# Row maxima of an attention kernel: their DMA is issued by GpSimd on its own queue

**Profile.** One profiled execution on the slowest core, in us unless ns is written; L12 is line 12 of the kernel. 1 busy time (PEld: TensorE's weight loads), 2 busy tenths in 40 slices (PEclk: granted clock), 3 DMA queues, 4 the chain that ended last, 5 costly groups with the idle time before them and its releaser, 6 DMA issues. The chain is left out here.

```text
span 687.4 us, 16878 instructions
## 1 busy us (share of the span) xinstructions
PE 581.0 (85%) x4924; PEld 415.8 (60%) x4925; DVE 436.7 (64%) x1734; ACT 365.5 (53%) x821; POOL 262.4 (38%) x379
## 2 busy tenths in 40 slices
PE   4369999999979999999999993569999999999910
PEld 1125555555444465555555542469999999999910
DVE  5776978779775787788788765724444444444328
ACT  1025765657654665666666550235555555555533
POOL 5040233324322322323221301047777667767510
PEclk9657999999997997999999997679999999999975
DMA  5576043061340340440610003801111111111267
GB/s 162 164 219 151 16 117 86 27 144 37 88 117 4 78 114 14 99 105 9 149 49 2 17 3 88 293 24 48 46 49 46 46 46 50 46 42 50 42 170 208
DMA packets 38924, 56.11 MB, mean 82 GB/s; under 512 B 7096, under 2 KB 30648, under 8 KB 37728
## 3 DMA queue, kind: packets, MB, share of 16 engines
q1 hardware_dynamic: 30096, 43.95, 24.6%
q0 software_dynamic: 4544, 9.32, 4.6%
q10 hardware_dynamic: 4224, 2.10, 1.0%
HBM read 39.79 MB, written 15.16 MB: 80 GB/s over the span
## 5 line engine op out<-in xcount | busy, mean ns | idle before, releaser
L940 DVE CUSTOM_DVE_ANT_0 masked_s<-s_ps,mask_s 128x256 bf16<-128x256 f32 (+3 forms) x512 | 224.8, 485 | 74.8 <-PE s_ps L1183 66.5
L660 ACT ACTIVATE work<-t_ps 128x512 f32<-128x512 f32 (+2 forms) x384 | 192.5, 530 | 134.7 <-PE t_ps L1199 132.7
L1197 PE MATMUL t_ps<-rep 75*128 75x256 bf16 (+3 forms) x512 | 146.4, 313 | 21.0 <-DMA rep<-max_t 9.0
L1183 PE MATMUL s_ps<-rep 72*128 72x256 bf16 (+3 forms) x512 | 138.6, 317 | 12.5 <-issue 10.0
L1082 DVE TENSOR_TENSOR work<-s_ps,work 128x512 f32<-128x512 f32 x71 | 49.1, 692 | 111.4 <-PE s_ps L1352 111.4
L1199 PE MATMUL t_ps<-mask_t,ident_b 128*128 128x128 bf16 x512 | 105.5, 225 | 0.0
L601 POOL DMA_INDIRECT work<-h_scr,token_i x71 | 71.6, 1008 | 65.3 <-issue 27.8
L1197 PEld LDWEIGHTS t_ps<-rep 75*128 75x128 bf16 x512 | 50.2, 100 | 66.6 <-ACT work L660 35.4
L608 POOL DMA_INDIRECT y_scr<-work,pair_i x71 | 70.1, 987 | 27.8 <-ACT work L721 23.4
L1352 PE MATMUL t_ps<-work,rep 128*128 128x128 f32 x568 | 79.0, 283 | 0.9 <-ACT work L711 0.5
L1211 PE MATMUL pv_ps<-work,v_aug 128*9 128x512 f32 (+3 forms) x1024 | 78.4, 448 | 0.0
(11 more groups left out here) (189 smaller groups left out, 750.4 us busy)
## 6 DMA issues: line engine op xcount, KB each, us to landing
rep<-q_scr SPq DMA_DIRECT2D x21, 384.0 KB
rep<-k_scr SPq DMA_DIRECT2D x7, 1152.0 KB
rep<-in_L_ffn_w SPq DMA_DIRECT2D x2, 2048.0 KB, 11.9
rep<-y_scr SPq DMA_DIRECT2D x16, 256.0 KB, 5.3
q_scr<-split_area SPq DMA_DIRECT2D x24, 128.0 KB, 2.4
k_scr<-split_area SPq DMA_DIRECT2D x24, 128.0 KB, 8.1
mod_rows<-mod_scr SPq DMA_DIRECT2D x1, 2304.0 KB, 8.8
h_scr<-h SPq DMA_DIRECT2D x8, 256.0 KB, 2.3
```

What stands on the lines that cost most here:

```text
L660: act.activation(probs[:, slot, heads[0]:heads[-1] + 1, KT_AT[kt]:KT_AT[kt] + KT_W[kt]], t_ps[u % T_BANKS][:, 0, 0:len(heads) * KT_W[kt]] ...
L940: ins = dve.tensor_tensor_reduce(masked_s[:, u % S_BANKS, i * w:(i + 1) * w], s_ps[u % S_BANKS][:, 0, i * w:(i + 1) * w], mask_s[:, SEQ - ...
L1183: ins = pe.matmul(at, q_rep[par][0:PROD, hd, qt * P:(qt + 1) * P], k_rep[par][0:PROD, hd, 0:w], start=True, stop=True)
L1197: pe.matmul(at, k_rep[par][0:ROWS, hd, kt * P:(kt + 1) * P], q_rep[par][0:ROWS, hd, kt * P:SEQ], start=True, stop=True)
```

**Old kernel.**

| what | value |
|---|---|
| median of 3 runs | 690.04 us |
| the profiled execution's own time, and its span | 689.43 us, 687.4 us |
| TensorE matmul busy, over the span | 581.0 us (85%) |
| TensorE matmul busy, from 60 to 405 us | 323.29 of 345 us |
| VectorE, ScalarE, GpSimd busy, from 60 to 405 us | 269.38, 213.91, 98.97 us |
| granted TensorE clock, from 60 to 405 us | 0.97 of full speed |
| DMA `rep<-max_t` | 32 issues of 12 KB |

**Reference program.**

```python
mod = (silu(c) @ wmod).reshape(8, 6, 1, 128); sa, ca, ga, sb, cb, gb = (mod[:, i] for i in range(6))
ga, gb = (sign(g) * maximum(abs(g), 0.25) for g in (ga, gb))
h = layernorm(x) * (1 + ca) + sa
q, k, v = (h @ W).reshape(b, t, 16, 8)            # q and k scaled by 8 ** -0.25
dot = where(causal, einsum('bqhd,bkhd->bhqk', q, k), -inf)
x = x + ga * (einsum('bhqk,bkhd->bqhd', softmax(dot), v).reshape(b, t, 128) @ Wo)
h = layernorm(x) * (1 + cb) + sb
x = x + gb * experts(h)                           # top 2 of 8, w0, w1: 128x512, wo: 512x128
```

**Modification.** The sync engine no longer issues the DMA of the row maxima. GpSimd issues it from a new function `maxima`: in group 0 inside `modulate` of the first layer norm, between the product that makes `normed` and the addition that makes `h1`; in group 1 between the split of q and that of k; in group 2 after the product of `wo`; in group 3 inside `modulate` of the second layer norm, at the same place. Where a group lacks `modulate`, it stands alone.

```diff
+        s_max_seen = sem("max_seen")
...
-                    if has(kind, g, 1):
-                        m, mg, mpar = n - 1, (g - 1) % GROUPS, par if g else 1 - par
-                        sp.wait_ge(s_maxt_out, m + 1)
-                        sp.dma_start(q_rep[mpar][PROD:ROWS, mg * GH:(mg + 1) * GH, :],
-                                     max_t[:, mg % 2, :])\
-                            .then_inc(s_max_in, 16)
...
-            def modulate(ln, b, dst, shift):
+            def modulate(ln, b, dst, shift, between=None):
...
                 pool.wait_ge(s_ln_normed[ln], b + 1)
                 if ln == "ln1" and isinstance(b, int) and b == 0:
                     pool.wait_ge(s_first_out, 1)
+                if between is not None:
+                    between()
...
+                    def maxima():
+
+                        m, mg, mpar = n - 1, (g - 1) % GROUPS, par if g else 1 - par
+                        apart(pool, m + 1)
+                        pool.wait_ge(s_maxt_out, m + 1)
+                        pool.sem_inc(s_max_seen, 1)
+                        pool.dma_start(q_rep[mpar][PROD:ROWS, mg * GH:(mg + 1) * GH, :],
+                                       max_t[:, mg % 2, :]).then_inc(s_max_in, 16)
+
                     if has(kind, g, 1):
                         split_max(n - 1, (g - 1) % 2)
                     if g == 0 and kind in (FIRST, MID):
                         if isinstance(b, int) and b == 1:
                             pool.wait_ge(s_mod_rest_in, 16)
-                        modulate("ln1", b + 1, h1[:, :, :], SA)
+                        modulate("ln1", b + 1, h1[:, :, :], SA, between=maxima if has(kind, g, 1) else None)
+                    elif g == 0 and has(kind, g, 1):
+                        maxima()
                     if g == 1 and kind in (FIRST, MID):
                         split("q", q_parts, q_rest, b + 1)
+                    if g == 1 and has(kind, g, 1):
+                        maxima()
+                    if g == 1 and kind in (FIRST, MID):
                         split("k", k_parts, k_rest, b + 1)
...
+                    if g == 2 and has(kind, g, 1):
+                        maxima()
                     if g == 3 and kind != FIRST:
-                        modulate("ln2", b - 1, h2[:, :, :], SB)
+                        modulate("ln2", b - 1, h2[:, :, :], SB, between=maxima if has(kind, g, 1) else None)
+                    elif g == 3 and has(kind, g, 1):
+                        maxima()
```

**Outcome.** The kernel now needs 5.2% more time.

The changed kernel takes 723.49 us (median of 6 runs, 715.1 to 730.48), against 685.79 us for the kernel before on the same chips (6 runs, 680.23 to 692.27). The ratio is 1.0515, with a 95% interval of 1.0458 to 1.0571: clearly slower.

What follows compares the result with a forecast made beforehand. The prediction took TensorE's first matmul of a group, waiting for the maxima's DMA, as the bound. It summed 9 (group 1) + 2 (groups 0 and 3) - 7 (own queue) = 4 us more: 694 us, range 683 to 706 us.

Steps and rivals of the forecast that it cites:

- That TensorE's first matmul of a group bounds the matter, through its wait for the maxima: Attention stage, TensorE busy 323 of 345 us: the change matters where that matmul waits for the maxima's DMA, 9.0 us.
- That in groups 0 and 3 a delay of about 1 us mostly fits into slack, 2 us in all: Groups 0 and 3: transfer and additions making h1 and h2 move back about 1 us each, mostly into slack; 2 us more.
- That group 1 loses 1.3 us in each of seven batches, 9 us: Group 1: GpSimd issues after splitting q; landing 3.1 us from issue, at 183.3, 1.3 us late; 9 us in seven batches.
- That a queue of its own takes away 7 us of the 9.0, those of group 2: TensorE's waits for the maxima: the transfer no longer stands behind q and k traffic, removing 7 of 9.0 us.
- the 3.2 us at the start: TensorE's longest wait for the maxima's DMA, at the start; the forecast said it need not go.
- The way to a slower end that the forecast named: Landing takes 3.6 us: group 1 loses 1.8 us, group 3 0.7 us, in each of seven batches; about 702 us.

**Why the prediction was wrong.**

The forecast was 694 us, no change beyond 1%; 723.49 us was measured, above the range of 683 to 706 us. The main cause is that group 3's transfer leaves late once GpSimd issues it. There it stands behind the product that makes `normed`, which ends 1.1 to 1.2 us after `max_t` is ready, and 0.7 us more pass before GpSimd's issue; TensorE had been using the rows 2.3 us after `max_t`, which is just what the transfer takes. It now waits 1.7 to 3.5 us in seven of eight batches, 16.0 us in all, of which some 3.5 us were idle time before too, where the loop turns over. With that one transfer put back on the sync engine's queue the kernel took 699.88 us, and the ratio fell from 1.0515 to 1.019; with only that transfer moved to GpSimd it took 710.52 us, a ratio of 1.0389.

- **That TensorE's first matmul of a group bounds the matter, through its wait for the maxima.** This held for the larger part: the wait grew from 9.0 to 31.5 us. The lower clock, below, came on top.
- **That in groups 0 and 3 a delay of about 1 us mostly fits into slack, 2 us in all.** This step failed, and it decided the outcome. No row of group 3 stood behind it: the rows read were of groups 1 and 2, with 3.8 and 4.6 us from issue to use, and group 3 has 2.3 us, no slack at all. The delay was under-sized too: 1.1 to 1.2 us for `normed`, and 0.7 us more before GpSimd's transfer is issued. Group 3's waits came to 16.0 us (0.2 before), group 0's to 2.0 us (none before), and the wait for the later `h1` of group 0 rose from 2.8 to 5.5 us. Holding back group 3's transfer until `normed` on the sync engine's own queue, without GpSimd's, cost 2.3%. Issuing it on GpSimd's queue but ahead of `normed` took group 3's waits from 16.0 to 5.3 us, 3.5 us of which came back as idle time where the loop turns over, and the loss from 5.15 to 3.84%. So both parts are there: the order accounts for 1.3 to 2.3 of the 3.25 to 3.9% of group 3, by these two runs, and which part is the larger they do not settle.
- **That group 1 loses 1.3 us in each of seven batches, 9 us.** The mechanism was right, the size was not. The issue at the end of the split of q came as forecast, but a transfer on GpSimd's queue lands there 2.1 to 2.4 us from issue and not 3.1, so the wait is at most 0.6 us in the six middle batches, 2.2 us in sum, where the same matmul had stood 0.34 us for ScalarE before. Not foreseen were 2.4 us more in the first batch, mostly for the same late issue (1.6 us), and 1.6 us in the last, where the transfer landed 3.2 us from its issue.
- **That a queue of its own takes away 7 us of the 9.0, those of group 2.** This failed. By the forecast's own reason, that the 3.2 us at the start need not go, at most 5.8 us could be removed; measured, the waits for the transfers that are issued in group 2 went from 5.7 to 4.1 us. Elsewhere a GpSimd transfer mostly lands in 2.1 to 2.4 us; in group 2, beside the copies of q and k on the other queue, it takes up to 4.6 us, as much as behind those copies on the same queue. What it waits for is not its turn in the sync engine's queue alone. The Trainium skill, "DMA: Bandwidth & Descriptors", section "Queues, rings and completion order", states that each DMA engine takes turns between the queues, a whole packet at a time. The landing of 4.6 us on a queue by itself agrees with queues that share engines; no run here shows the packets' turns. Nor is the load on the engines alone the reason: in a batch where group 1's transfer landed in 2.1 us the DMA engines were busy 0.52 of the time from issue to use, and 0.40 beside a transfer of group 2 that took 4.6 us.
- **Left out: the clock.** The sum counted waits only. In the profiled executions TensorE's matmuls in the attention stage took 11.5 us longer. Between 60 and 400 us those of 512 columns took the 0.61 to 0.63 us of 1.2 GHz in five stretches and not two (from 166.45, 219.96, 270.82, 321.86 and 369.66 us), each within 2 us of a wait for the maxima. Of the 30 us by which the stage grew, 18.5 are idle time and 11.5 slower matmuls. The kernel that only held back group 3's transfer shows it best: in its profile 6.7 us more wait for the maxima, but 13.5 us more busy time. That the waits bring the lower clock is argued from their order in time; no run set the two apart.

The way to a slower end that the forecast named was a landing of 3.6 us, by which group 1 loses 1.8 us in each of seven batches and group 3, by its order, 0.7 us. The landing was not that late in group 1. The order of group 3 did cost, but 1.7 to 3.5 us a batch, and the 702 us were short by 21 us.

What stays open is why 0.7 us pass between `max_t` (or `normed`) and GpSimd's issue, where the sync engine needs 0.03 us, and 0.02 to 0.18 us when it was made to wait for `normed` too. It is there in groups 0, 2 and 3, where GpSimd has waited for something; in group 1 the issue follows the split of q at once. No run took it apart.

**What to carry to other kernels.**

Read the slack of a transfer at every place from which it is issued, as the time from its data being ready to its first use, less the time that the transfer takes: one place of four here had none, and that one carried most of the loss. An engine that issues a DMA between its other work issues it in program order, and whatever stands ahead is added to the landing. Where TensorE is the bound, count a wait of it more than once: the matmuls behind it may run at the lower clock (here 13.5 us more busy time beside 6.7 us more wait, in the kernel that held back one transfer).

**What the runs showed of the hardware.**

- Waits of little more than a microsecond were followed by the lower clock: with group 3's transfer held back, a wait of 1.45 us was followed within 0.4 us by 512-column matmuls of 0.61 to 0.63 us, and a stretch of 9 us had a mean granted clock of 0.63. The same length of wait was not always followed by it: one of 1.80 us in the same run, at 253.53, was not. The kernel before shows a fall without a long wait, at 269.56.
- A transfer of 12 KB takes the same on either queue where no other traffic runs, 2.1 to 2.4 us from its issue to the matmul that waited for it; what differs is the time ahead of the issue, 0.03 us on the sync engine and, where it has waited, 0.7 us on GpSimd. The Trainium skill, "DMA: Bandwidth & Descriptors", section "Issuing engine by pattern", calls the sync and scalar engines' path generally the faster and GpSimd's the more flexible; these 0.7 us agree with it.
